# A two-layer graph network: the pair sums of the second layer kept in SBUF for its last stage, with centred output weights

**Profiler page.** The page is one execution under the profiler, slowest core; times in us unless marked ns, Lnnn a source line. Parts: engine busy times, 40 slices in busy tenths (PEclk is TensorE's granted clock), DMA queues, the critical chain, the costliest instruction groups (busy, mean ns, idle before and its releaser), DMA issues. The chain is left out here.

```text
span 1973.8 us, 28091 instructions
## 1 busy us (share of the span) xinstructions
PE 1806.1 (92%) x10645; PEld 549.4 (28%) x10645; DVE 1657.1 (84%) x1342; ACT 1380.9 (70%) x1494; POOL 1348.5 (68%) x1188
## 2 busy tenths in 40 slices
PE   5888888626999999999999999999999999999994
PEld 3433333611222222222222222222222222222221
DVE  4777776544999999999999998999999999999984
ACT  2888888204777777777777777777777777777761
POOL 0656555005778787887878787878788787878770
PEclk9999999557999999999999999999999999999997
DMA  7989882027122223223222222222222222222115
GB/s 230 301 280 304 272 281 98 0 46 127 44 69 67 71 68 80 68 68 78 66 72 70 68 68 67 68 73 68 78 71 66 80 68 70 67 70 68 49 47 181
DMA packets 182992, 201.62 MB, mean 102 GB/s; under 512 B 25194, under 2 KB 141930, under 8 KB 182408
## 3 DMA queue, kind: packets, MB, share of 16 engines
q1 hardware_dynamic: 160492, 181.08, 31.2%
q10 hardware_dynamic: 22364, 18.75, 3.1%
HBM read 172.15 MB, written 27.64 MB: 101 GB/s over the span
## 5 line engine op out<-in xcount | busy, mean ns | idle before, releaser
L1449 DVE COPY_PREDICATED t_tile<-code_tile,l_ps 128x1024 f32<-128x1024 int8 x1024 | 1340.4, 1311 | 136.9 <-PE l_ps L1504 48.3
L1296 POOL TENSOR_SCALAR t_tile<-r_rows_sb,tau_f 128x1024 f32<-128x1024 f32 x1024 | 1131.0, 1117 | 359.8 <-PE l_ps L1518 298.2
L1377 ACT ACTIVATE l_ps<-l_ps 128x1024 f32<-128x1024 f32 x1024 | 1032.4, 1008 | 403.4 <-PE l_ps L1494 380.9
L1518 PE MATMUL l_ps<-t_tile,xw_pair 128*64 128x512 f32 x4096 | 1109.4, 620 | 0.0
L1494 PE MATMUL l_ps<-i_table,j_table 12*128 12x512 bf16 x2048 | 399.0, 387 | 44.1 <-DMA i_table<-i_rows 40.4
L1504 PE MATMUL l_ps<-i_table,j_table 6*128 6x512 bf16 x2048 | 399.0, 386 | 4.0 <-ACT l_ps L1377 3.2
L1494 PEld LDWEIGHTS l_ps<-i_table,j_table 12*128 12x128 bf16 x2048 | 96.3, 91 | 876.9 <-issue 540.4
L475 POOL TENSOR_SCALAR t<-r_bc,tau 128x1024 f32<-128x1024 f32 x128 | 176.6, 1393 | 153.8 <-PE u_ps L606 110.1
L1518 PEld LDWEIGHTS l_ps<-t_tile,xw_pair 128*64 128x64 f32 x4096 | 203.4, 135 | 234.4 <-issue 232.0
L501 DVE SCALAR_TENSOR_TENSOR t<-tp,t 128x1024 f32<-128x1024 bf16 x128 | 150.6, 1218 | 71.3 <-ACT code_t L526 68.2
L597 PE MATMUL u_ps<-t,x_w 128*64 128x512 f32 x512 | 129.0, 626 | 36.9 <-DVE t L501 30.0
(11 more groups left out here) (166 smaller groups left out, 353.4 us busy)
## 6 DMA issues: line engine op xcount, KB each, us to landing
raw<-in_adj SPq DMA_DIRECT2D x32, 2048.0 KB, 9.9
code_tile<-codes_t SPq DMA_DIRECT2D x512, 128.0 KB, 2.3
codes_t<-code_t ACTq DMA_DIRECT2D x64, 256.0 KB, 3.5
r_rows_sb<-r_rows SPq DMA_DIRECT2D x32, 512.0 KB, 10.5
rec_bc<-rec_rows SPq DMA_DIRECT2D x30, 256.0 KB, 4.3
acc_t<-acc_sb SPq DMA_DIRECT2D x15, 512.0 KB, 3.3
sums_in<-acc_t SPq DMA_DIRECT2D x14, 512.0 KB, 6.8
j_table<-j_rows SPq DMA_DIRECT2D x4, 288.0 KB
```

The source lines that it names most:

```text
L1296: nc.gpsimd.tensor_scalar(t_tile[:, n % T_TILES, e, :], r0_rows[:, v % 2, e, :], NEVER, g.tau_f[:, jt, h:h + 1], ALU.min, ALU.max).then_in ...
L1377: nc.scalar.activation(half, half, ACT.Relu, scale=-1.0).then_inc(rectified, 1)
L1449: nc.vector.copy_predicated(t_tile[:, n % T_TILES, e, :], code_tile[:, n % CODE_TILES, :], slot[s % SLOTS1].rearrange("p c k -> p (c k)")) ...
L1518: last = nc.tensor.matmul(acc[e * F:(e + 1) * F, c, :], xw_pair[:, q % 2, jt, e, :], t_tile[:, n % T_TILES, e, c * BANK:(c + 1) * BANK], s ...
```

**Old kernel.**

| quantity | value |
|---|---|
| median of 3 runs | 1980.23 us (1974.49 to 1991.43) |
| the profiled execution, its own time | 1975.63 us |
| span of the profiled execution | 1973.8 us |
| mean granted TensorE clock | 0.958 of full speed |
| TensorE matmul busy | 1806.1 us, 92% |
| VectorE busy | 1657.1 us, 84% |
| ScalarE busy | 1380.9 us, 70% |
| GpSimd busy | 1348.5 us, 68% |

**Task.**

```python
# x: (4096, 64) float32, adj: (4096, 4096) int32 of 0 and 1
def layer0(x, adj, W, a):                 # one head
    h = x @ W
    e = leaky_relu((h @ a[:64])[:, None] + (h @ a[64:])[None, :], 0.01)
    e = where(adj > 0, e, -1e12)
    return elu(softmax(e, axis=1) @ h)

def layer1(x, edges, Qw, Qb, Kw, Kb, Vw, Vb, a, Pw, Pb):    # 8 heads, 8 edge types
    Q, K, V = x @ Qw + Qb, x @ Kw + Kb, x @ Vw + Vb
    S1, S2 = einsum('id,kdh->ikh', Q, a[:, :512]), einsum('jd,kdh->jkh', K, a[:, 512:])
    k = clip(edges, 0, 7)
    e = S1[rows[:, None], k] + S2[rows[None, :], k]
    e = where(edges[..., None] >= 0, leaky_relu(e, 0.2), 0)
    out = einsum('ijh,jhd->ihd', softmax(e, axis=1), V.reshape(n, 8, 64)).reshape(n, 512)
    return out @ Pw + Pb

x = layernorm(x + layer0(x, adj, ...))
x = layernorm(x + layer1(x, adj, ...))    # layernorm over the 64 features, eps 1e-5
```

**Change tried.** The sums of all visits stay in SBUF: visits 0 to 10 in `early_sums`, 11 to 14 in the half of `xw_pair` that the last head pair doesn't use, the last in `last_sums` as before. The stores to `acc_dram` and the reload are gone. Each row of the output weights and the bias have their mean over the 64 output features subtracted in `prepare`, and the residual already has mean zero, so `final` has no passes for the mean. The last visit is projected ahead of its division with its sums as the stationary operand, against a [128, 130] matrix made in `between` whose last two columns pick the denominators; the result has targets as rows, is divided there and is added to the residual by GpSimd. The variance's scaling and epsilon move into the square root's activation, and one square root is issued at the start of `final`. `SETTLE_AT` loses its fifth entry, `EARLY` is 11, and the second program is altered to fit.

```diff
...
             general = general_buffers(g, middle)
+        g.xw_pair = sb("xw_pair", [P, 2, NT, 2, F], F32)
+        g.early_sums = sb("sums_all", [P, EARLY, IBM], F32)
         layer1(nc, g, general)
...
                                     over_rows(g.ones[0:F, :], [F, H, P]), ALU.mult).then_inc(fold_in, 1)
+            step(nc.vector.tensor_reduce(pw_sum[:], pw_sb[:], AX.X, ALU.add))
+            step(nc.vector.tensor_reduce(pb_sum[:], pb_sb[:], AX.X, ALU.add))
+            nc.vector.scalar_tensor_tensor(pw_sb[:], over_columns(pw_sum[:], [F, H, F]), -1.0 / F, pw_sb[:],
+                                           ALU.mult, ALU.add).then_inc(fold_in, 1)
+            nc.vector.scalar_tensor_tensor(pb_sb[:], pb_sum[:].to_broadcast([1, F]), -1.0 / F, pb_sb[:],
+                                           ALU.mult, ALU.add).then_inc(fold_in, 1)
             dve.wait_ge(pe_maxT, 1)
...
             step(nc.vector.tensor_reduce(off_max[:], g.off_sum[:], AX.X, ALU.max))
+            step(nc.vector.memset(g.w_last[:], 0.0))
+            step(nc.vector.memset(g.eps[:], EPS))
+            for e in range(2):
+                rows = slice(e * F, (e + 1) * F)
+                step(nc.vector.tensor_copy(g.w_last[rows, e * F:(e + 1) * F], g.vp_fold[rows, QUADS - 1, :]))
+                step(nc.vector.tensor_copy(g.w_last[rows, 2 * F + e:2 * F + e + 1],
+                                           g.ident[rows, (e + 1) * F - 1:(e + 1) * F]))
 
...
 
+def sums_of_visit(g, v):
+
+    if v == LAST:
+        return g.last_sums
+    if v < EARLY:
+        return g.early_sums[:, v, :]
+    late = g.xw_pair[:, QUADS % 2, :, :, :].rearrange("p t e c -> p (t e c)")
+    return late[:, (v - EARLY) * IBM:(v - EARLY + 1) * IBM]
+
+
 def layer1(nc, g, general):
...
         STEPS1 = 2 * TILES1
+
+        def sums_of(v):
+
+            return sums_of_visit(g, v)
 
...
                         sp.wait_ge(acc_read, 2 * v + 2)
-                        sp.dma_start(g.den_dram[v], acc_sb[F - 1:P:F, v % 2, :]).then_inc(den_stored, 16)
+                        sp.dma_start(g.den_dram[v], sums_of(v)[F - 1:P:F, :]).then_inc(den_stored, 16)
                     elif stage == 1:
...
                         sp.dma_start(rows, den_sp[:, v % 2, :]).then_inc(rec_stored, 16)
-                    elif stage == 3:
+                    else:
                         sp.wait_ge(rec_stored, 16 * (v + 1))
                         if v >= 1:
                             sp.wait_ge(scaled, v)
                         for e in range(2):
                             sp.dma_start(rec_bc[e * F:(e + 1) * F, :],
                                          g.rec_dram[v, e:e + 1, :].to_broadcast([F, IBM])).then_inc(rec_in, 16)
-                    else:
-                        sp.wait_ge(scaled, v + 1)
-                        sp.dma_start(sums_at(v), acc_sb[:, v % 2, :]).then_inc(g.sums_out[visits[v][1]], 16)
 
...
                     act.wait_ge(multiplied, 2 * NT * (v + 1) - 1 + c)
-                    if v >= 2 and c == 0:
-                        act.wait_ge(g.sums_out[visits[v - 2][1]], 16 * (visits[v - 2][0] + 1))
-                    into = g.last_sums if v == LAST else acc_sb[:, v % 2, :]
-                    nc.scalar.activation(into[:, c * BANK:(c + 1) * BANK], acc[:, c, :],
+                    nc.scalar.activation(sums_of(v)[:, c * BANK:(c + 1) * BANK], acc[:, c, :],
                                          ACT.Copy).then_inc(acc_read, 1)
...
 def final(nc, g):
 
     sem = g.sem
-    IN = 4
-    LOADS = N // BANK
-    PAIRED = LOADS // 2
     HP = H // 2
     TB = BANK // P
-    NTN = NT // PAIRED
-    sums_loaded = [sem(f"sums_loaded{n}") for n in range(IN)]
+    NTN = NT // NBM
+    WIDE = 256
+    last_made, divided, last_joined = sem("last_made"), sem("divided"), sem("last_joined")
     projected, p_copied, turned = sem("projected"), sem("p_copied"), sem("turned")
-    dve_step = sem("final_dve_step")
-    centered, squares, var_ready, root = sem("centered1"), sem("squares1"), sem("var1"), sem("root1")
+    dve_step, pool_step = sem("final_dve_step"), sem("final_pool_step")
+    added, squares, var_ready, root = sem("added"), sem("squares1"), sem("var1"), sem("root1")
     out_ready, out_stored = sem("out_ready"), sem("out_stored")
-    den_set, den_made, inverted, scaled = sem("den_set"), sem("den1_made"), sem("last_inverted"), sem("last_scaled")
     with ExitStack() as local:
-        den_at = g.sb("den_at", [P, 2, F], F32, local)
-        rec_bc = g.sb("rec_last", [P, IBM], F32, local)
-        sums = g.sb("sums_in", [P, IN, HP, BANK], F32, local)
         p_sb = g.sb("p_sb", [P, 2, BANK], F32, local)
+        rec_l = g.sb("rec_last", [P, NTN, 2], F32, local)
+        y = g.sb("y", [P, NTN, 2, F], F32, local)
         o = g.sb("o", [P, NT, F], F32, local)
         sq = g.sb("sq", [P, NT, F], F32, local)
-        mean = g.sb("mean", [P, NT], F32, local)
         var = g.sb("var", [P, NT], F32, local)
         rec = g.sb("rec1", [P, NT], F32, local)
+        warm = g.sb("warm", [P, 1], F32, local)
         p_ps = local.enter_context(nc.psum_tensor("p_ps", [P, 2, BANK], F32))
-        o_ps = local.enter_context(nc.psum_tensor("o_ps", [P, PAIRED, TB, 2, F], F32))
-        den_ps = local.enter_context(nc.psum_tensor("den_ps", [P, 2, BANK], F32))
+        o_ps = local.enter_context(nc.psum_tensor("o_ps", [P, 2, TB, 2, F], F32))
+        last_ps = local.enter_context(nc.psum_tensor("last_ps", [P, NTN, WIDE], F32))
         last_sums = g.last_sums
         block = local.enter_context(nc.Block())
         out_tiles = g.out.rearrange("(t p) c -> p t c", p=P)
 
-        def tiles(m):
-
-            return slice(m * NTN, (m + 1) * NTN)
+        def tiles(b):
+
+            return slice(b * NTN, (b + 1) * NTN)
 
         @block.sync
         def _(sp):
-            for n in range(LOADS):
-                b, i = divmod(n * BANK, IB1)
-                if n * BANK % IBM == 0:
-                    sp.wait_ge(g.sums_out[n * BANK // IBM], 16 * (QUADS - (n * BANK // IBM == NBM - 1)))
-                if n >= IN:
-                    sp.wait_ge(projected, (n - IN) // 2 + 1)
-                for group in range(GROUPS):
-                    pairs = PAIRS - (group == GROUPS - 1 and n * BANK // IBM == NBM - 1)
-                    src = g.acc_dram[b * GROUPS + group, :, 0:pairs, i:i + BANK]
-                    sp.dma_start(sums[:, n % IN, group * PAIRS:group * PAIRS + pairs, :],
-                                 src).then_inc(sums_loaded[n % IN], 16)
-            for m in range(PAIRED):
-                sp.wait_ge(out_ready, m + 1)
-                sp.dma_start(out_tiles[:, tiles(m), :], o[:, tiles(m), :]).then_inc(out_stored, 16)
-            sp.wait_ge(out_stored, 16 * PAIRED)
+            for b in range(NBM):
+                sp.wait_ge(out_ready, b + 1)
+                sp.dma_start(out_tiles[:, tiles(b), :], o[:, tiles(b), :]).then_inc(out_stored, 16)
+            sp.wait_ge(out_stored, 16 * NBM)
 
         @block.tensor
         def _(pe):
-            def project(m):
-
-                for h in range(2):
-                    n = 2 * m + h
-                    pe.wait_ge(sums_loaded[n % IN], 16 * GROUPS * (n // IN + 1))
-                if m >= 2:
-                    pe.wait_ge(p_copied, m - 1)
-                for q in range(HP):
-                    kept = m == PAIRED - 1 and q == HP - 1
-                    if kept:
-                        pe.wait_ge(scaled, 1)
+            def project(b):
+
+                if b >= 2:
+                    pe.wait_ge(p_copied, b - 1)
+                pairs = HP - (b == NBM - 1)
+                for q in range(pairs):
                     for h in range(2):
-                        rows = last_sums[:, h * BANK:(h + 1) * BANK] if kept else sums[:, (2 * m + h) % IN, q, :]
-                        last = nc.tensor.matmul(p_ps[h * F:(h + 1) * F, m % 2, :], g.vp_fold[:, q, :], rows,
-                                                start=(q == 0), stop=(q == HP - 1))
+                        last = nc.tensor.matmul(p_ps[h * F:(h + 1) * F, b % 2, :], g.vp_fold[:, q, :],
+                                                sums_of_visit(g, q * NBM + b)[:, h * BANK:(h + 1) * BANK],
+                                                start=(q == 0), stop=(q == pairs - 1))
                 last.then_inc(projected, 1)
 
-            def turn(m):
-                pe.wait_ge(p_copied, m + 1)
+            def turn(b):
+                pe.wait_ge(p_copied, b + 1)
+                if b >= 2:
+                    pe.wait_ge(added, b - 1)
                 for t in range(TB):
-                    last = nc.tensor.transpose(o_ps[:, m, t, :, :].rearrange("p h c -> p (h c)"),
-                                               p_sb[:, m % 2, t * P:(t + 1) * P], g.ident[:])
+                    last = nc.tensor.transpose(o_ps[:, b % 2, t, :, :].rearrange("p h c -> p (h c)"),
+                                               p_sb[:, b % 2, t * P:(t + 1) * P], g.ident[:])
```

(149 more changed lines are left out.)

**Estimate beforehand.** TensorE bounds the loop, which gains nothing; the 49.5 us tail waits on the reload. Matmuls, projections, turns, two normalisations and the store end the span 21 us earlier; less 1 us charged, 1980.2 - 20 = 1960, said as 1959, range 1950 to 1968.

**Outcome.** The edit saved 1.2% of the run time.

The kernel after takes 1956.95 us, median of 17 runs (1946.40 to 1971.97), beside 1981.01 us of before in its 17. The ratio is 0.9875, 95% interval 0.985 to 0.9901: 24.8 us less (1981.01 x 0.0125), with an interval of 19.6 to 29.7 us. The profiled execution has a span of 1955.5 us.

What follows compares the result with a forecast made beforehand.

Steps and rivals of the forecast that it cites:

- main mechanism: Tail behind the pair loop: with nothing loaded, TensorE hardly rests and the span ends 21 us earlier; the loop gains nothing.
- where the chain leaves TensorE: Last stage: projections and turns follow without a gap until 1943.5, then two normalisations of 3.3 us and a 3 us store.
- the price of eight matmuls: Start of the tail: eight small matmuls take about 3 us, estimated from four transposes in 0.66 us.
- one reading: Tail of the kernel before: projections partly at the lower clock, 0.71 granted from 1933 to 1940, 6.36 us for 16 records.
- The passes for the mean: Each block's normalisation, 5.05 us: reduction and subtraction 0.68 each, two small scalings 0.2 each; 1.75 goes, 3.3 stays.
- the shorter reciprocal: Last visit's division in the tail: the long reciprocal becomes one of 16 columns; no time given.
- The charge of 1 us: Ahead of the loop: four more VectorE operations in preparation and eight or so small middle-stage ones, partly hidden, cost 1 us.
- the new placement in SBUF: Pair loop, strongest way to slower: placement disturbs its 1500 us by 3%, giving 2005 us; slower had chance 0.02.

**Why the prediction held.**

The prediction was 1959 us in a range of 1950 to 1968, about 20 us less than before; the kernel took 1956.95, and 24.8 us less than before (19.6 to 29.7). Its main mechanism is what the runs show: the time goes with the reload in the last stage, and the loop gives nothing. Two of its steps missed, where the chain leaves TensorE and the price of eight matmuls, and one reading joined two stretches; they are told below.

**The main cause.** The kernel before stored the sums of 15 visits and loaded them again in the last stage. These loads are 14 x 512 KB and 2 x 256 KB, 7.9 MB, which moved mostly at 350 to 405 GB/s, so they take about 20 us by themselves (an estimate); TensorE rested 6.8 us for the first half and 5.3 for the second. In the kernel after nothing is loaded, and the stage behind the last read of the sums takes 27.1 us instead of 49.5. With the loads and stores alone put back it took 46.2 us, with them alone taken out of the kernel before 34.0 us. So the reload is worth 15.5 us taken out first and 19.1 us taken out last, of the 22.4; some 1.5 of the 19.1 are a slower transfer in that one execution, where the first projection began 10.9 us behind the last read of the sums and not 9.4 as before.

**The reload costs more than its waits, by the clock.** The prediction read in the kernel before that projections behind a wait run at the lower clock: 16 records in 6.36 us, beside a granted clock of 0.71. That 0.71 belongs to another stretch, with the first projection and part of the second in it; over the 6.36 us themselves the trace has 0.57, against 3.5 to 3.6 us at 1.00 in the kernel after. So the clock was lower than the prediction read. The link between a rest and the clock was tested by itself: with the first projection merely held back by 6.64 us and nothing loaded, its first 12 records took 5.18 us instead of 2.80, at a mean granted clock of 0.58 (mostly the lower of the two levels, 1.2 and 2.4 GHz), and the stage grew by 9.1 us. About 2.4 us of that are the clock. The Trainium skill, "TensorE: Matmul & The Clock Gate", in "HAM oscillation — how this bites in real kernels", tells of this pattern: a wait for data lets the gate close, and the next group of matmuls starts cold. The run with the projection held back agrees, with a rest of 6.64 us in which no transfer was waited for.

**The passes for the mean.** The prediction took 1.75 us off each block's normalisation, for the mean's two passes and two small scalings, and let 3.3 stay; measured are 3.28 to 3.32. With the weights not centred and the mean's passes and their scaling back, a block took 4.94 us, four stood in a row, and the stage took 32.8 us, 5.7 more. This is the second part of the gain. It only pays so because the reload is gone: beside the reload all the other parts together were worth 3.3 us (49.5 to 46.2; about 4.8 but for the slower transfer), since VectorE stood idle for turned blocks there, 16.7 and 9.3 us.

**The last visit.** The prediction named the shorter reciprocal, of 16 columns instead of 1024, and gave it no term in its sum. In the kernel after with the old way of dividing, the reciprocal still took 6.56 us and the stage only 1.1 us more, 0.8 of them for the last projection's extra pair of heads. Two kernels between before and after divide the 22.4 us: 15.5 for the sums kept in SBUF (49.5 to 34.0), 1.2 for the last visit, the square root's table and the variance's scaling together (34.0 to 32.8), 5.7 for the mean (32.8 to 27.1). The 1.2 is not the 1.1: beside the mean's passes VectorE is the bound, the first addition comes 0.4 us sooner (10.4 to 10.0 us behind the last read), the table load no longer stands in the first block, and each block loses 0.1 us of scaling.

**The square root's table.** One square root at the start of the last stage takes the table load there. The Trainium skill, "ScalarE: Activation LUTs", section "What ACT_TABLE_LOAD costs", measures about 1283 ns for the load; the trace agrees, with 1283 ns in the kernel before. With the sums kept in SBUF alone, where that load still fell into the first block's normalisation, this block took 5.41 us (1949.12 to 1954.53) and the next 5.04, so some 0.4 us of the load showed; in the kernel before it fell into a block off the chain.

**Terms that were mis-sized, each small.** The eight matmuls of the last visit were put at 3 us and took 2.02. The chain was said to leave TensorE at the third turn and have two normalisations behind it; it left at the second turn, at 14.1 us into the stage, and had three, because the third turn came 3.31 us behind the second, just as long as a normalisation. So this step was wrong in its path and cost nothing. By the prediction's own sum the stage ends at about 1953 from 1924.3, 28.7 us, and it took 27.1: 1.0 of the 1.6 us are the eight matmuls, the rest the projections and the start. The charge of 1 us for the added operations ahead of the loop can't be refined much: the first layer began at 46.2 to 47.6 us in four executions with centred weights and at 46.2 to 46.3 in three without, 0.6 us later on average, the later the later the weights had landed. The middle stage, from its first reduction to the last copy of the pieces, took 73.0 us against 73.5, so its added operations cost nothing that shows.

**What stays open.** The last stage accounts for 22.4 us less about 0.6 of preparation; the timed difference is 24.8 with an interval from 19.6. The 3.0 us between them lie inside the interval. Each stage time is that of one execution, and the slower transfer above shows that a stage with a reload can move by 1.5 us. The pair loop took 1504.2 to 1508.5 us in seven executions with no order by stores or placement, and the stretch ahead of it moved over 15 us with the same first layer. So no gain in the loop is shown, nor a loss from the new placement in SBUF.

**What to carry to other kernels.**

A stage behind the main loop that begins with a reload pays for the transfer, for the rest of TensorE, and for the lower clock behind each rest (rests of 5.3 to 8.5 us here); here 7.9 MB kept in SBUF were worth 15 to 19 us. Take the feeding wait away first, and measure the smaller savings of the next engine after that: the other parts of the change were worth 3.3 us beside the reload (some 1.5 more but for a slower transfer) and 6.9 us without it. Where whole runs scatter by more than the gain, compare the same stage in the two traces, cut at the same instruction.

**What the runs showed of the hardware that was not expected.**

The matmuls with 128 x 128 float32 weights and only 130 moving columns took 2.02 us for 16 records, where 3 us had been estimated from four 128-row float32 transposes in 0.66 us. A single record lasts 0.28 to 0.29 us in both, so their starts are 0.12 us apart in both: (2.02 - 0.28) / 15 and (0.66 - 0.29) / 3. Dividing the 0.66 us by four counts the end of the last transpose into each, and gives 0.165 us. And the clock came back within one projection: behind a rest of 6.64 us the first 12 records took 5.18 us and the 12 of the next block 2.74.
